# The first interaction layer's pairs laid out anew, its last chunk in one fp32r pass

**Trace summary.** One profiled execution on the slowest core, in us unless ns is written; L12 is line 12 of the kernel. 1 busy time (PEld: TensorE's weight loads), 2 busy tenths in 40 slices (PEclk: granted clock), 3 DMA queues, 4 the chain that ended last, 5 costly groups with the idle time before them and its releaser, 6 DMA issues.

```text
span 664.1 us, 11748 instructions
## 1 busy us (share of the span) xinstructions
PE 633.3 (95%) x2502; PEld 457.1 (69%) x2502; DVE 547.1 (82%) x1357; ACT 483.7 (73%) x1695; POOL 404.6 (61%) x490
## 2 busy tenths in 40 slices
PE   0589999999999999999999999999999999999998
PEld 0257767777777777777777777777777777766563
DVE  2468888988898989898989889888989898888741
ACT  0347868787878778787878787877778787986742
POOL 5778877776858494858576776858492531122420
PEclk9999999999999999999999999999999999999999
DMA  7464242314140404031221314140404000600000
GB/s 214 110 168 103 59 117 46 93 15 125 14 124 9 127 7 128 7 100 36 66 71 42 95 18 119 14 123 9 129 7 130 2 5 0 239 5 1 0 1 0
DMA packets 66834, 44.52 MB, mean 67 GB/s; under 512 B 47457, under 2 KB 50401, under 8 KB 66546
## 3 DMA queue, kind: packets, MB, share of 16 engines
q1 hardware_dynamic: 61682, 42.85, 22.3%
q0 software_dynamic: 5120, 1.32, 2.9%
HBM read 40.89 MB, written 1.94 MB: 64 GB/s over the span
## 4 chain that ended last, share of the span: by engine, by line
PE 84%; POOL 7%; DVE 3%; issue 3%; DMA 2%; SPq 1%; ACT 0%; DVEq 0%; POOLq 0%
PE y L482 20%; PE y L483 19%; PE y L484 19%; PE ps_x L469 12%; PE y L490 5%; POOL rows L789 4%; POOL xb L684 2%; PE y L558 2%; PE y L537 2%; DVE acc L718 2%; DVE acc L727 1%; PE y L579 1%; PE y L569 1%; PE y L567 1%; PE y L568 1%
## 5 line engine op out<-in xcount | busy, mean ns | idle before, releaser
L625 ACT ACTIVATE y<-y,embs 128x128 f32<-128x128 f32 x1286 | 351.7, 354 | 69.8 <-PE y L484 68.2
L482 PE MATMUL y<-w_hi,x_hi 128*128 128x512 f32 (+1 forms) x640 | 301.6, 471 | 2.7 <-issue 1.6
L718 DVE SCALAR_TENSOR_TENSOR acc<-y,embs,acc 128x128 f32<-128x128 f32 x954 | 270.2, 345 | 15.8 <-PE y L484 0.5
L727 DVE TENSOR_TENSOR acc<-y,acc 128x512 f32<-128x512 f32 x322 | 222.0, 690 | 48.2 <-ACT y L625 32.8
L483 PE MATMUL y<-w_lo,x_hi 128*128 128x512 f32 (+1 forms) x640 | 247.6, 387 | 0.0
L484 PE MATMUL y<-w_hi,x_lo 128*128 128x512 f32 (+1 forms) x640 | 246.5, 385 | 0.0
L789 POOL DMA_INDIRECT rows<-in_table,idx x160 | 153.6, 960 | 55.7 <-issue 40.4
L482 PEld LDWEIGHTS y<-w_hi,x_hi 128*128 128x128 f32 x640 | 120.2, 188 | 56.0 <-issue 11.8
L483 PEld LDWEIGHTS y<-w_lo,x_hi 128*128 128x128 f32 x640 | 120.5, 188 | 44.0 <-issue 21.9
L803 POOL TENSOR_TENSOR halves<-acc 128x256 f32<-128x256 f32 x64 | 47.2, 737 | 148.8 <-DVE acc L718 135.8
L484 PEld LDWEIGHTS y<-w_hi,x_lo 128*128 128x128 f32 x640 | 120.2, 188 | 24.0
(11 more groups left out here) (59 smaller groups left out, 219.9 us busy)
## 6 DMA issues: line engine op xcount, KB each, us to landing
xb<-xt SPq DMA_DIRECT2D x112, 234.0 KB
xa<-xt SPq DMA_DIRECT2D x16, 234.0 KB
rows<-in_table,idx POOLq DMA_INDIRECT x160, 2.5
outer<-in_w SPq DMA_DIRECT2D x1, 2496.0 KB, 13.4
xb<-in_w SPq DMA_DIRECT2D x1, 2496.0 KB, 10.5
embd<-embs SPq DMA_DIRECT2D x128, 10.0 KB
xt<-rows SPq DMA_DIRECT2D x80, 20.0 KB, 1.6
emb_t<-xt SPq DMA_DIRECT2D x16, 78.0 KB
```

What stands on the lines that cost most here:

```text
L482: nc.tensor.matmul(o[:, 0:n], hi, w_hi[:, c], start=True, stop=False)
L625: last = nc.scalar.mul(to[:, c], ps[:, c], embs[:, par, t, f:f + 1])
L718: nc.vector.scalar_tensor_tensor(out=a[:, c], in0=ps[:, c], scalar=embs[:, par, t, f:f + 1], in1=a[:, c], op0=ALU.mult, op1=ALU.add).then_ ...
L727: nc.vector.tensor_tensor(a[:, 0:n], ps[:, 0:n], a[:, 0:n], ALU.add).then_inc(s_chain, 1)
```

**Old kernel.**

| | before |
|---|---|
| median of 3 runs | 668.94 us |
| the profiled execution, its own time | 666.01 us |
| its span | 664.1 us |
| TensorE (PE) busy | 633.3 us, 95% |
| VectorE (DVE) busy | 547.1 us, 82% |
| ScalarE (ACT) busy | 483.7 us, 73% |
| GpSimd (POOL) busy | 404.6 us, 61% |
| PE in the chain that ended last | 84% |

**Reference program.**

```python
def _cin_layer(X0, Xi, W, b):                 # H = 128 channels in each of three layers
    Wr = W.reshape(H, F0_, Fi)                # F0_ = 39; Fi = 39, 128, 128
    return jnp.einsum('hjk,bjd,bkd->bhd', Wr, X0, Xi) + b[None, :, None]
...
Xi = X0                                       # (512, 39, 16)
for W, b in Ws:
    Xi = _cin_layer(X0, Xi, W, b)
    res.append(Xi.sum(axis=2))
z = jnp.concatenate(res, axis=1)
h = jnp.concatenate([z, dense_ctx], axis=1)
h = jnp.maximum(h @ W_top1 + b_top1, 0.0)
h = jnp.maximum(h @ W_top2 + b_top2, 0.0)
return h @ W_top3
```

**Change tried.** Four chunks (2 to 5) take eleven pairs more each, so that they fill 128 rows. That leaves 34 pairs for the last chunk (number 6), where each stands in three rows, 102 in all. For groups 1 to 15 ScalarE makes the high part of all 102 products and clears the products of copies 0 and 1; GpSimd subtracts, which gives -high, -high and the low part. With weights -w_hi, w_hi - w and w_hi on the three copies, one fp32r matmul gives w_hi*high + w_lo*high + w_hi*low. Group 0 keeps an fp32 matmul for this chunk, with weights on copy 0 only. The loads of the last chunk become eight DMAs (issued by ScalarE's queue for group 0), and three more feed the added rows.

```diff
-PP = NF * NSH
+SH = NCH - 1
+NX = 11
+XTRA = {2: 0, 3: 1, 4: 37, 5: 38}
+LEFT = ((11, 18, 1), (29, 39, 1), (11, 19, 0), (30, 39, 0))
+COPIES = 3
...
-              q=[], r=[12.5, 22.5, 32.5, 42.5], kinds=KINDS)
+              q=[], r=[12.5, 22.5, 32.5, 42.5], s=5, t=[7], kinds=KINDS)
...
+        def fetch_copies(eng, g, par):
...
+            for k0, k1, row in LEFT:
+                n = COPIES * (k1 - k0)
+                eng.dma_start(xa6[p:p + n, par, :], rows_of(19 + k0, k1 - k0)).then_inc(s_ab[par][SH], 16)
+                eng.dma_start(xb[p:p + n, par, SH, :], rows_of(k0 + row, k1 - k0)).then_inc(s_ab[par][SH], 16)
+                p += n
...
-                for c in range(NCH):
-                    sp.dma_start(xb[0:PP, par, c, :], rows_at(XBASE[c], 1)).then_inc(s_ab[par][c], 16)
+                for c in range(SH):
+                    sp.dma_start(xb[0:PR[0], par, c, :],
+                                 rows_of(XBASE[c], (1, NF), (1, NSH))).then_inc(s_ab[par][c], 16)
+                    if c == 1:
+                        more = slice(PR[0], PR[0] + NX)
+                        sp.dma_start(xa[more, par, :], rows_of(19, (1, NX))).then_inc(s_ax[par], 16)
+                        for c2 in (2, 4):
+                            sp.dma_start(xb[more, par, c2:c2 + 2, :],
+                                         rows_of(XTRA[c2], (1, NX), (1, 2))).then_inc(s_ax[par], 16)
+                if not (isinstance(g, int) and g == 0):
+                    fetch_copies(sp, g, par)
...
+                if c == SH and not (isinstance(g, int) and g == 0):
+                    pe.wait_ge(s_w6, 1)
+                    pe.wait_ge(s_signed, count(g, 1, 0))
+                    nc.tensor.matmul(ps_x1[:, :], w6[0:PR[c], :], signed, start=False, stop=True).then_inc(s_l0, 1)
+                    return
...
+            def high_part(g, par):
+                act.wait_ge(s_prod, count(g, NCH, 0))
...
+                nc.scalar.copy(high, products)
+                nc.scalar.mul(products, products, signs[0:PR[SH], 2:3]).then_inc(s_high, 1)
...
+            act.wait_ge(s_xt, 96)
+            fetch_copies(act, 0, 0)
...
+            nc.vector.tensor_scalar(w6_signed[:, :], w6_hi[:, :].bitcast(F32), signs[:, 0:1], None,
+                                    op0=ALU.mult).then_inc(s_w6s, 1)
...
+            nc.vector.scalar_tensor_tensor(out=w6[:, :], in0=w0s[:, SH, :], scalar=signs[:, 1:2],
+                                           in1=w6_signed[:, :], op0=ALU.mult, op1=ALU.add).then_inc(s_w6, 1)
...
+            def signed_parts(g, par):
+                pool.wait_ge(s_high, count(g, 1, 0))
...
+                nc.gpsimd.tensor_tensor(signed, xb[0:PR[SH], par, SH, :], high.bitcast(F32),
+                                        ALU.subtract).then_inc(s_signed, 1)
```

More of the change, by code:

```diff
@@ L35, with field_of @@
 NCH = 7
-PP = NF * NSH
+SH = NCH - 1
 XROWS = 2 * NF - 20
-XBASE = [17 - NSH * c for c in range(NCH - 1)] + [0]
-SHIFTS = [[19 - base - r for r in range(NSH)] for base in XBASE]
+XBASE = [17 - NSH * c for c in range(SH)]
+NX = 11
+XTRA = {2: 0, 3: 1, 4: 37, 5: 38}
+LEFT = ((11, 18, 1), (29, 39, 1), (11, 19, 0), (30, 39, 0))
+COPIES = 3
+def field_of(row):
+    return (row - 19) % NF
+PAIRS = [[(j, field_of(base + j + r)) for j in range(NF) for r in range(NSH)] for base in XBASE]
+for c, row in XTRA.items():
+    PAIRS[c] += [(j, field_of(row + j)) for j in range(NX)]
+PAIRS.append([(k, field_of(k + row)) for k0, k1, row in LEFT for k in range(k0, k1) for _ in range(COPIES)])
+COPY_OF = [n for k0, k1, _ in LEFT for _ in range(k0, k1) for n in range(COPIES)]
+PR = [len(pairs) for pairs in PAIRS]
 NS = 10
@@ L63 @@
               n=[4.5, 14.5, 24.5, 34.5], g=[3 + 1.5 * i for i in range(QF)], p=[20 + 2.2 * c for c in range(NCH)],
-              q=[], r=[12.5, 22.5, 32.5, 42.5], kinds=KINDS)
+              q=[], r=[12.5, 22.5, 32.5, 42.5], s=5, t=[7], kinds=KINDS)
 FIRST = dict(MIDDLE, m=[9 + 3.2 * c for c in range(NCH)], q=[0.1 * c for c in range(NCH)],
-             g=[13, 15, 17, 19, 23, 25, 27, 29, 33, 34], p=[35 + 0.5 * c for c in range(NCH)])
+             g=[13, 15, 17, 19, 23, 25, 27, 29, 33, 34], p=[35 + 0.5 * c for c in range(NCH)], s=11, t=[12.7])
 LAST = dict(MIDDLE, o=[21, 30, 38, 50], kinds=KINDS_LAST)
@@ L89, in act_order @@
              if at["kinds"][t][k] != "D"]
-    steps += [(at["e"] + 0.5, ("E", 0, 0)), (at["x1"][0], ("X", 0, 0))]
+    steps += [(at["e"] + 0.5, ("E", 0, 0)), (at["x1"][0], ("X", 0, 0)), (at["s"], ("S", 0, 0))]
     return steps + [(s + O_ACT, ("O", t, 0)) for t, s in enumerate(at["o"])]
 def pool_order(at):
-    return [(x, (kind.upper(), i, 0)) for kind in "gpqr" for i, x in enumerate(at[kind])]
+    return [(x, (kind.upper(), i, 0)) for kind in "gpqrt" for i, x in enumerate(at[kind])]
 def in_bodies(order):
@@ L188, in loads, with build @@
     return count(g, each // 2, each if par == 0 else each // 2)
-def build(nc, table, ids, first_row, ident_in, w0a, w0b, w1, w2, b0, b1, b2,
+AB = [32] + [16] * (SH - 1) + [16 * 2 * len(LEFT)]
+XTRA_LOADS = 16 * 3
+def build(nc, table, ids, first_row, ident_in, signs_in, w0a, w0b, w1, w2, b0, b1, b2,
           wt1, wt1c, bt1, wt2, bt2, wt3, ctx_t, xt, out):
@@ L205, in build @@
         w_lo = sb("w_lo", [P, NF * H], F32R)
-        w0s = sb("w0s", [P, NCH, H])
+        w0s = sb("w0s", [P, NCH + 1, H])
+        w6_hi = sb("w6_hi", [P, H], F32R)
+        w6_signed = sb("w6_signed", [P, H])
+        w6 = sb("w6", [P, H], F32R)
+        signs = sb("signs", [P, 3])
         outer = sb("outer", [P, NJ, B])
@@ L210, in build @@
         xa = sb("xa", [P, 2, GC])
+        xa6 = sb("xa6", [P, 2, GC])
         xb = sb("xb", [P, 2, NCH, GC])
@@ L232, in build @@
         b1r = sb("b1r", [P, H])
-        h1 = sb("h1", [P, 4, B])
+        parts = sb("parts", [P, 2, GC], F32R)
         y = [pb(f"y{i}")[:, :] for i in range(YB)]
@@ L252, in build @@
         s_prod_first = sem("s_prod_first")
+        s_ax = [sem("s_ax0"), sem("s_ax1")]
+        s_w6hi = sem("s_w6hi")
+        s_w6s = sem("s_w6s")
+        s_w6 = sem("s_w6")
+        s_high = sem("s_high")
+        s_signed = sem("s_signed")
         s_l0 = sem("s_l0")
@@ L293, in build @@
         w1_raw = outer_flat[:, 0:NF * H]
-        w0a_raw = outer_flat[:, NF * H:(NF + NCH) * H]
-        w0b_raw = outer_flat[:, (NF + NCH) * H:(NF + 2 * NCH) * H]
+        w0a_raw = outer_flat[:, NF * H:(NF + NCH + 1) * H]
+        w0b_raw = outer_flat[:, (NF + NCH + 1) * H:(NF + 2 * NCH + 2) * H]
         w0s_f = w0s[:, :, :].rearrange("p c h -> p (c h)")
@@ L305, in build @@
         x_sum0, x_sum2 = z0[:, :], x2[:, :, :].rearrange("p t h -> p (t h)")
-        h1_sb = [h1[:, m, :] for m in range(4)]
+        h1_sb = [w2_raw[:, m * B:(m + 1) * B] for m in range(4)]
+        high, signed = parts[0:PR[SH], 0, :], parts[0:PR[SH], 1, :]
         h2_sb = [xa[:, m, :] for m in range(2)]
@@ L320, in bank, with rows_of @@
             return y[bank_number(g, what, own)]
+        def fetch_copies(eng, g, par):
+            def rows_of(base, n):
+                return bass.AP(xt.tensor, g * GC + base * B * D, [[B * D, n], [0, COPIES], [1, GC]])
+            p = 0
+            for k0, k1, row in LEFT:
[3 more added lines that the diff above has]
+                p += n
         block = es.enter_context(nc.Block())
@@ L328, in _ @@
             sp.dma_start(ident[:, :], ident_in).then_inc(s_const, 16)
+            sp.dma_start(signs[:, :], signs_in).then_inc(s_const, 16)
             sp.dma_start(bias[:, 0:1], b0).then_inc(s_const, 16)
@@ L350, in fetch, with rows_of @@
             def fetch(g, par):
[L352 to L357, removed]
-                for c in range(NCH):
-                    sp.dma_start(xb[0:PP, par, c, :], rows_at(XBASE[c], 1)).then_inc(s_ab[par][c], 16)
+                def rows_of(base, *dims):
+                    return bass.AP(xt.tensor, g * GC + base * B * D, [[n * B * D, m] for n, m in dims] + [[1, GC]])
+                sp.dma_start(emb_t[0:NF, par, :], rows_of(19, (1, NF))).then_inc(s_embt[par], 16)
+                sp.dma_start(xa[0:PR[0], par, :], rows_of(19, (1, NF), (0, NSH))).then_inc(s_ab[par][0], 16)
+                for c in range(SH):
[9 more added lines that the diff above has]
+                    fetch_copies(sp, g, par)
             def diagonal(g, par):
@@ L411, in _ @@
                 for c in range(NCH):
-                    sp.wait_ge(s_ab[par][c], NG // 2 * (32 if c == 0 else 16))
+                    sp.wait_ge(s_ab[par][c], NG // 2 * AB[c])
+                sp.wait_ge(s_ax[par], NG // 2 * XTRA_LOADS)
             sp.dma_start(w2_raw, w2).then_inc(s_w2, 16)
@@ L468, in first_layer @@
                         pe.wait_ge(s_x1, count(g, 2, 0))
-                nc.tensor.matmul(ps_x1[:, :], w0s[0:PP, c, :], xb[0:PP, par, c, :], start=(c == 0),
-                                 stop=(c == NCH - 1)).then_inc(s_l0, 1)
+                if c == SH and not (isinstance(g, int) and g == 0):
```

(73 more changed lines are left out.)

3 lines of the change are left out of this document (2 added, 1 removed).

**Outcome.** Run time went up by 1.2%.

The kernel after the change takes 676.64 us (median of 4 runs, 676.08 to 677.91) against 669.10 us before (4 runs on the same chip): ratio 1.0121, 95% interval 1.0101 to 1.0142. It is slower by 7.5 us by the medians and 8.1 us by the ratio, where 8.2 us faster was forecast.

What follows compares the result with a forecast made beforehand. TensorE, busy 120.00 of 120 us, was taken to bound the kernel. From 668.9 us, 9.5 came off for shorter matmuls and 1.3 was added for the start: 660.7 us, between 658.0 and 665.5.

Steps and rivals of the forecast that it cites:

- The price of the matmul: Last chunk, groups 1 to 15: one fp32r matmul (0.23 us) replaces an fp32 one (0.86 us), worth 0.63 us a group.
- more rows in the other fp32 matmuls cost nothing: First layer's six other fp32 matmuls: they keep their 512 columns, so added rows should cost nothing.
- all of it comes off the time: TensorE's stream: whatever leaves it shortens the time if no other engine takes its place; 9.5 us in all.
- the 15 of the sum: Groups 1 to 15: each was counted as gaining 0.63 us, 15 * 0.63 = 9.5 us.
- The parts are made some twenty slots ahead of their matmul, so it shouldn't wait: New parts from ScalarE and GpSimd: made early enough that their matmul shouldn't wait; no time was booked.
- The forecast's strongest way to the other side: Every group: ScalarE's extra 1.1 us delays VectorE and PSUM banks; TensorE waits 0.9 us, 13.5 us, about 674; slower 0.05.
- The start: Group 0: no gain; about 290 KB more loads cost some 1.1 us, new weights a few tenths; 1.3 us taken.

**Why the prediction was wrong.**

The kernel became slower by 1.2%, 8.1 us, where 8.2 us faster was forecast. **The main cause is a loss in the first group that was hardly in the sum, beside a gain that was booked at more than twice what it can give.** In the profiles the way to group 0's first outer product, some 60 us, became 7.9 us longer, where 1.3 were forecast: 2.6 until the second layer starts, as more loads hold up group 0's products, and 5.3 behind that, where ScalarE waited 4.81 us for the next group's products and TensorE 3.10 us behind it. The eleven steady groups gave 1.5 us and not 6.9: with nothing but the last chunk's matmul shortened in the old kernel (to 136 of its 512 columns, the others left out) a group goes from 35.60 to 35.27 us and not to 34.97, and the place of one new short tile takes it to 35.47.

In whole kernels, by their ratios to the kernel before: that shortened matmul alone gives 0.9946; the whole change, but one copy in group 0, the short tile last and ScalarE's part for group 1 made later, 1.0008; the same with three copies, 1.0073; the change as it was, 1.0121. In microseconds: -3.6, +4.1, +4.3, +3.2. The first three ran on three different chips, and the steps contain how often the clock was low. Pairs on one chip give 2.3 us for the late part and 1.6 us for the tile. The 4.3 us can't be taken for the price of the copies: another kernel with three copies ran on the chip of the one with one copy and took 669.63 us against 669.79. Of the 4.1, the profiles show 1.1 us in group 1 (38.68 instead of 37.55 us), where ScalarE's new passes cost 1 us; ahead of it they show 3.9 us, part of that at a granted clock of 0.80 and 0.77.

**The price of the matmul was right.** An fp32r matmul in place of the fp32 one was to save 0.63 us a group; it takes 0.24 us where 0.86 were taken out. That more rows in the other fp32 matmuls cost nothing held too: in group 0 their halves start 0.43 us apart with 117 rows before and with 128 after.

**That all of it comes off the time was the step that failed in the steady groups.** The forecast took "TensorE 120.00 of 120 us busy, VectorE 107" to mean that VectorE had room. It has none where it matters. In the 6.5 us of a group's last ten slots (tile 3) no first-layer matmul slows TensorE down, and VectorE gets its results faster than it can add them: its own work for a tile takes 7.9 us. VectorE in the new kernel with the short tile last and the late part, start and length, idle time in brackets:

```profile
286.12 0.69 DVE L809 TENSOR_TENSOR acc<-y,acc 128x512 f32<-128x512 f32 x1 [0.64 <-ACT y L700]
286.85 1.13 DVE L800 SCALAR_TENSOR_TENSOR acc<-y,embs,acc 128x128 f32<-128x128 f32 x4
...
305.77 0.87 DVE L800 SCALAR_TENSOR_TENSOR acc<-y,embs,acc 128x128 f32<-128x128 f32 x3
307.41 0.69 DVE L809 TENSOR_TENSOR acc<-y,acc 128x512 f32<-128x512 f32 x1 [0.77 <-ACT y L700]
```

For 20 us, from 286.12 to 306.6 us, there is not one wait of VectorE's. The kernel before had such a stretch already, from 281.46 to 302.0 us, so its own trace could have shown it:

```profile
281.46 0.69 DVE L727 TENSOR_TENSOR acc<-y,acc 128x512 f32<-128x512 f32 x1 [0.62 <-ACT y L625]
...
301.13 0.87 DVE L718 SCALAR_TENSOR_TENSOR acc<-y,embs,acc 128x128 f32<-128x128 f32 x3
303.10 0.69 DVE L727 TENSOR_TENSOR acc<-y,acc 128x512 f32<-128x512 f32 x1 [1.10 <-ACT y L625]
```

The fp32 matmul that was shortened stood right before tile 3 and gave VectorE 0.63 us to catch up; without it TensorE comes to PSUM banks (the buffers of its results) that VectorE hasn't emptied yet at the tile's end. With the matmul alone shortened in the old kernel, and in three variants of the new one, a group took 35.27 or 35.28 us instead of 35.60; 34.97 was due. With 1.6 us of VectorE's work (four additions at 0.29 instead of 0.69 us) taken out of tile 3, TensorE's two waits of 0.1 us there vanished and a group took 35.07 us. An average of 89% over 120 us hid a stretch at 100%. The gain also came in fewer groups than the 15 of the sum: with the matmul alone shortened the eleven steady groups gave 3.7 us and the steps before and behind them 0.1; why those gave nothing was not looked into. The last 0.1 us is a distance between fp32r matmuls of 0.230 instead of 0.229 us; what makes it I leave open.

**The place of the tiles wasn't in the sum at all.** A new tile of 3 fp32 a partition was allocated ahead of the tiles that hold the first layer's products, x1's two parts and all others. The distance between fp32r matmuls went from 0.2289 to 0.2331 us at 1.00 granted clock, with the fp32 ones unchanged. An unused tile of that size in the old kernel, and nothing else, gave 0.2331 us and 4.3 us more time (ratio 1.0064, 1.0043 to 1.0086); with the tile moved to the end the new kernel went back to 0.230. It cost the new kernel less, 1.6 us between two variants on one chip (673.09 to 671.51), which fits faster matmuls running into VectorE; no run shows that by itself. The stationary operand of these matmuls is among the tiles that moved, the moving one is not; whether that is it was not isolated. By the Trainium skill's page "TensorE: Matmul & The Clock Gate", section "Back-to-back issue gap", a matmul of 512 columns at full clock has a gap of about 216 ns by itself, and about 131 ns in a stream of weight loads and matmuls; its formula for the full clock has the columns alone in it. The trace agrees with neither: this stream of fp32r matmuls has 229 and 233 ns.

**"The parts are made some twenty slots ahead of their matmul, so it shouldn't wait" looked at the wrong wait; this is the step that failed in group 0.** The matmul never waited. The engine that makes the part did: in group 0 GpSimd makes the next group's products late, and ScalarE's pass stood in order ahead of its scalings at slot 11. ScalarE waited 4.81 us and TensorE behind it 3.10 us. With the passes at slots 22 and 24.7 the way to the first outer product went from 24.1 to 18.6 us, and the kernel was 2.3 us faster. The forecast's strongest way to the other side was this mechanism in every group (13.5 us); it was there in group 0, and for 1 us in group 1, which took 37.67 us instead of 38.62 when the passes covered 8 columns. It was not in the steady groups. That this way's 674 us lies near the measured 676.6 is luck.

**The start was sized too small.** 1.3 us was forecast for 290 KB more. The second layer began 2.6 us later in the profile of the new kernel, and up to 5.2 us later in its variants. From SyncE's issue of its first load for group 0 to the end of VectorE's last product it took 15.5 us instead of 12.5, and 15.1 to 15.8 in all six kernels with three copies. With one copy in group 0 it took 14.2, so the copies' bytes are 1.3 of the 3.0 us. The other 1.7 us came with nineteen loads instead of nine and almost no more bytes, a term that the forecast didn't have. On top comes the clock. With TensorE's gaps among its first seven matmuls it fell to 0.80, 0.50 and 0.85 in three stretches of 4 us in one variant (0.50 is 1.2 GHz) and stayed at 1.00 in the new kernel itself and in two more with the same gaps. It also fell to 0.57 in the old kernel with an unused tile, whose loads were the old ones. So what the copies do to the clock isn't shown.

**The clock at the end stays open.** The tail took 49.1 us in the old kernel's profile and 51 to 53 us in most of the others, where the granted clock fell to between 0.50 and 0.91 in stretches of 5 us. But the old kernel with the unused tile had that too (50.9 us), the kernel with the shorter additions didn't (49.2), and the old kernel's own runs with a mean clock of 0.992 instead of 1.0 took some 4.5 us more. No run here separates what the change adds to that.

**What to carry to other kernels.**

Before a gain is booked in full, look at the next engine's timeline around the instruction that goes, and not at its average share: a long instruction on the bottleneck can be the pause in which its consumer catches up. A new pass on an engine with a fixed order has to be placed by when its input is ready in the first iteration too, and the first iteration's loads need a sum of their own, in bytes and in number, even where the steady ones have room. Try short tiles allocated last: here an unused 12 bytes a partition ahead of the matmuls' stationary operands cost 0.6%. And put variants whose difference matters on one chip, beside each other: here a step between chips came out as 4.3 us where the loads themselves took 1.3 us less.

**What the runs showed of the hardware that I had not expected.**

- The start-to-start distance of fp32r matmuls over 512 columns depends on where tiles lie: 0.2289 us, and 0.2331 us with a tile of 12 bytes a partition ahead, at a granted clock of 1.00 and with no wait. The fp32 matmul of 512 columns didn't move (1.09 us with its successor in both).
- Runs of one unchanged kernel differ by 5 us with the mean granted clock, from 664.3-665.5 us at 1.0 to 669.3-669.5 us at 0.992. In the profiles the low clock came in spells of 4 to 12 us in the first 70 us and in the tail. It didn't go by the gaps alone: after 2.09 us without a matmul it fell to 0.57 in the old kernel with the unused tile, and it stayed at 1.00 through gaps of 2.12 and 2.37 us at the start of the kernel whose new passes cover 8 columns.
- Issuing a DMA of 21 to 30 rows of 2 KB, each row of memory read three times, took 0.69 to 0.81 us (the first 1.41), and 0.28 to 0.58 us for 7 to 10 rows. It doesn't go by the rows alone: a load of 117 rows took 0.8 us too, and the two loads of 22 rows that the edit left as they were went from 0.58 and 0.60 us to 0.33 and 0.35 when the other queue's loads became smaller.
